# Windowed attention: mixing the values from the turned probabilities where they lie, instead of from a spread band

## The edit

The turned probabilities are read where they lie. A tile's partitions are then 32 keys of one window in each strip of 32, once for the window before and once for the own window; so the values are kept twice, as they are and shifted by 32 tokens (`v_before`, two DMA copies per sequence). Mixing becomes 240 products per sequence, each with 32 rows of values (64 features, the stationary side) and 32 columns of probabilities, in two parts of four windows each. A part writes the two banks of `wide`, one bank per window strip, and ScalarE copies both out at once. `band` and its zeroing go; the scores wait for the copies of the mixing out of `wide`; the output product now waits for its bank itself. The orders on TensorE, VectorE, GpSimd and ScalarE are written anew (ScalarE's is left out here; its pipeline is a stage shorter).

```diff
-MIXES = PAIRS // 2
+MIXES = 2
+MIX_WINDOWS = TILE_WINDOWS // MIXES
...
-        band = sb("band", [P, 2 * TILE_WINDOWS + 1, HEADS * WINDOW])
+        side = A_GROUPS * TOKENS
+        flat = sb("flat", [P, 4 * side])
+        v_before = [flat[:, i * half:(i + 1) * half].rearrange("p (t n) -> p t n", t=TILES) for i in range(2)]
...
-            def spread_band(tile):
-
-
-
-                for w in range(TILE_WINDOWS):
-                    wq = tile * TILE_WINDOWS + w
-                    src = slice(w * WINDOW, (w + 1) * WINDOW)
-                    sp.dma_start(band[src, wq + tile, :], probs_t[src, tile, 1, :]).then_inc(band_ready[tile], 16)
-                    if wq > 0:
-                        key_tile, key_w = divmod(wq - 1, TILE_WINDOWS)
-                        dst = slice(key_w * WINDOW, (key_w + 1) * WINDOW)
-                        sp.dma_start(band[dst, wq + key_tile, :], probs_t[src, tile, 0, :])\
-                          .then_inc(band_ready[tile], 16)
+            def shift_values(layer, seq, odd, place):
+
+                n = layer * SEQS + seq
+                sp.wait_ge(v_ready, nth(n, TILES, TILES - 1))
+                if place not in (0, 1):
+                    sp.wait_ge(mixed, nth(n - 2, MIXES, MIXES - 1))
+                sp.dma_start(v_before[odd][WINDOW:P, :, :], v_sb[odd][0:P - WINDOW, :, :]).then_inc(v_shifted[odd], 16)
+                sp.dma_start(v_before[odd][0:WINDOW, 1, :], v_sb[odd][P - WINDOW:P, 0, :]).then_inc(v_shifted[odd], 16)
...
-                for tile in range(TILES):
-                    sp.wait_ge(probs_turned, nth(layer * SEQS, TILES, tile))
-                    spread_band(tile)
-                with nc.Fori(1, SEQS, engines=[sp.engine], hint_back_edge=True) as seq:
-                    n = layer * SEQS + seq
-                    for tile in range(TILES):
-                        sp.wait_ge(probs_turned, nth(n, TILES, tile))
-                        sp.wait_ge(mixed, nth(n - 1, MIXES, MIXES - 1))
-                        spread_band(tile)
+                for place in range(2):
+                    shift_values(layer, place, place % 2, place)
+                with nc.Fori(2, SEQS - 1, 2, engines=[sp.engine], hint_back_edge=True) as at:
+                    shift_values(layer, at, 0, None)
+                    shift_values(layer, at + 1, 1, None)
...
             def project(layer, seq, odd, place, u):
...
                 if u >= 2:
+                    pe.wait_ge(cos_done, nth(n, UNITS, u - 2))
                     pe.wait_ge(sin_done, nth(n, UNITS, u - 2))
...
             def scores(layer, seq, odd, place, tile):
...
-                    pe.wait_ge(lowered, nth(n - 1, TILES, TILES - 1))
+                    pe.wait_ge(att_ready, nth(n - 1, MIXES, MIXES - 1))
...
             def mix(layer, seq, odd, place, j):
 
+
                 n = layer * SEQS + seq
                 if j == 0:
-                    for tile in range(TILES):
-                        pe.wait_ge(band_ready[tile], nth(n, 1, 0) * (16 * BAND_COPIES[tile]))
-                    pe.wait_ge(v_ready, nth(n, TILES, TILES - 1))
-                    pe.wait_ge(attn_added, nth_of_used(n, 1, -1))
+                    pe.wait_ge(probs_turned, nth(n, TILES, TILES - 1))
+                    pe.wait_ge(v_shifted[odd], (n + 2 - odd) * (16 * SHIFT_COPIES // 2))
                 else:
                     pe.wait_ge(att_ready, nth(n, MIXES, j - 1))
-                cut = (TILE_WINDOWS + 1) * WINDOW
-                for i in range(2):
-                    pair = 2 * j + i
-                    for side in range(2):
-                        rows = slice(side * HEAD_DIM, (side + 1) * HEAD_DIM)
-                        at = (side * PAIRS + pair) * WINDOW
-                        feats = slice((2 * pair + side) * HEAD_DIM, (2 * pair + side + 1) * HEAD_DIM)
-                        mm(out_ps[rows, i * TOKENS:i * TOKENS + cut], v_sb[odd][:, 0, feats],
-                           band[:, 0:TILE_WINDOWS + 1, at:at + WINDOW], start=True, stop=False, skip_group_check=True)
-                        last = mm(out_ps[rows, i * TOKENS + P:(i + 1) * TOKENS], v_sb[odd][:, 1, feats],
-                                  band[:, TILE_WINDOWS + 1:, at:at + WINDOW], start=False, stop=True,
-                                  skip_group_check=True)
+                for pair in range(PAIRS):
+                    for tile in range(TILES):
+                        for block in range(2):
+                            for i in range(MIX_WINDOWS):
+                                w = j * MIX_WINDOWS + i
+                                rows = slice(w * WINDOW, (w + 1) * WINDOW)
+                                first = tile == 0 and w == 0
+                                if first and block == 0:
+                                    continue
+                                at = (pair * TILES + tile) * WINDOW
+                                for side in range(2):
+                                    feats = slice((2 * pair + side) * HEAD_DIM, (2 * pair + side + 1) * HEAD_DIM)
+                                    head = (side * PAIRS + pair) * WINDOW
+                                    last = mm(wide_half[i][side * HEAD_DIM:(side + 1) * HEAD_DIM, at:at + WINDOW],
+                                              (v_before if block == 0 else v_sb)[odd][rows, tile, feats],
+                                              probs_t[rows, tile, block, head:head + WINDOW],
+                                              start=first or block == 0, stop=block == 1, skip_group_check=True)
                 last.then_inc(mixed, 1)
 
             def unify(layer, seq, odd, place):
 
                 n = layer * SEQS + seq
                 pe.wait_ge(att_ready, nth(n, MIXES, MIXES - 1))
+                pe.wait_ge(attn_added, nth_of_used(n, 1, -1))
                 for pair in range(PAIRS):
                     product = mm(out_ps[:, 0:TOKENS], w_o_sb[:, pair, :], att_t[:, pair, :], start=pair == 0,
                                  stop=pair == PAIRS - 1)
...
@@ TensorE: attention_step @@
                 if on_d:
                     unify(*d)
                 if on_b:
-                    turn_unit(*b, 1, 0)
+                    turn_unit(*b, 0, 1)
                 if on_a:
                     project(*a, 1)
                 if on_b:
-                    turn_unit(*b, 1, 1)
-                if on_a:
-                    project(*a, 2)
-                if on_b:
-                    scores(*b, 0)
-                    turn_unit(*b, 2, 0)
+                    turn_unit(*b, 1, 0)
                 if place == SEQS + 1:
                     pe.wait_ge(in_ff, (layer + 1) * (16 * FF_LOADS))
                 if place == SEQS + 1:
...
                 if on_c:
                     mix(*c, 0)
                 if on_b:
+                    turn_unit(*b, 1, 1)
+                if on_a:
+                    project(*a, 2)
+                if on_b:
+                    turn_unit(*b, 2, 0)
+                if on_c:
+                    mix(*c, 1)
+                if on_b:
                     turn_unit(*b, 2, 1)
                 if on_a:
                     project(*a, 3)
                 if on_b:
                     turn_unit(*b, 3, 0)
-                if on_c:
-                    mix(*c, 1)
+                    scores(*b, 0)
+                    turn_unit(*b, 3, 1)
                 if on_a:
                     project_v(*a, 0)
                 if on_b:
-                    turn_unit(*b, 3, 1)
-                if on_c:
-                    mix(*c, 2)
-                if on_b:
                     scores(*b, 1)
                 if on_a:
                     turn_unit(*a, 0, 0)
-                if on_c:
-                    mix(*c, 3)
-                if on_a:
-                    turn_unit(*a, 0, 1)
                     project_v(*a, 1)
...
@@ ScalarE: take_out @@
                 if j == 0 and place != 0:
                     act.wait_ge(unified, nth(n - 1, 1, 0))
-                av(att_t[:, 2 * j:2 * j + 2, :], out_ps[:, :].rearrange("p (c n) -> p c n", c=2), ACT.Copy)\
+                cols = slice(j * MIX_WINDOWS * WINDOW, (j + 1) * MIX_WINDOWS * WINDOW)
+                av(att_t[:, :, :].rearrange("p c (t n) -> p (c t) n", t=TILES)[:, :, cols]
+                   .rearrange("p m (w i) -> p m w i", w=MIX_WINDOWS),
+                   wide[:, :].rearrange("p (w m i) -> p m w i", w=MIX_WINDOWS, i=WINDOW), ACT.Copy)\
                     .then_inc(att_ready, 1)
...
@@ GpSimd: attention_step @@
                     rotate(*a, 0)
-                    bound_squares(*a, 0)
                 if on_b:
                     scale_unit(*b, 3)
                 if on_a:
+                    bound_squares(*a, 0)
+                    rotate(*a, 1)
                     add_logarithms(*a, 0)
-                    rotate(*a, 1)
+                    bound_squares(*a, 1)
                     newton(*a, 0)
-                    bound_squares(*a, 1)
                     scale_unit(*a, 0)
```

(109 more changed lines are left out.)

## What the kernel has to compute

```python
for i in range(DEPTH):                        # 6 layers
    x = attn_layer(shift_tokens(x), Wqkv[i], q_scale[i], k_scale[i], Wo[i]) + x
    x = ffn_layer(shift_tokens(x), ln_g[i], ln_b[i], W1[i], b1[i], W2[i], b2[i]) + x

def attn_layer(x, Wqkv, qs, ksc, Wo):
    q, k, v = jnp.split(x @ Wqkv, 3, -1)      # by heads; q and k normed, scaled, rotated
    ...
    out = local_attention(q, k, v)
    return out.transpose(0, 2, 1, 3).reshape(b, n, INNER) @ Wo

def local_attention(q, k, v):                 # w = WINDOW = 32, nw = 8 windows
    bq = q.reshape(b, h, nw, w, d)
    bk2, bv2 = look(k), look(v)               # each window's own 32 rows behind those of the window before
    sim = jnp.einsum('bhwie,bhwje->bhwij', bq, bk2) * QK_SCALE
    sim = jnp.where(mask, -jnp.finfo(sim.dtype).max, sim)
    attn = jax.nn.softmax(sim, -1)
    return jnp.einsum('bhwij,bhwje->bhwie', attn, bv2).reshape(b, h, n, d)
```

## Where the time went without the edit

| what | value |
| --- | --- |
| median of three runs | 4103.73 us (4085.63 to 4109.85) |
| profiled execution | 4095.73 us, span 4093.9 us |
| busy: PE, DVE, POOL, ACT | 87%, 71%, 59%, 49% of the span |
| 1300 to 1420 us (settled steps) | PE 111.24, DVE 98.08, POOL 100.86, ACT 65.95 us busy of 120; granted clock 0.99 |
| chain that ended last, by engine | PE 53%, issue 15%, DVE 11%, SPq 8%, DMA 5%, ACT 4%, POOL 3% |
| copies into `band` | 1440, 64 KB each, 2.0 us from issue to landing |

### Profiler output for the unedited kernel

How to read it: one execution, slowest core, us unless ns; L and a number is a source line. 1 busy time by engine, 2 the same in 40 slices (tenths; PEclk the granted TensorE clock), 3 DMA queues, 4 the chain that set the end, 5 groups by cost and what they waited for, 6 DMA issues and landing times.

```text
span 4093.9 us, 112144 instructions
## 1 busy us (share of the span) xinstructions
PE 3541.3 (87%) x42918; PEld 2255.2 (55%) x43110; DVE 2901.0 (71%) x3073; ACT 2018.7 (49%) x3416; POOL 2400.0 (59%) x2565
## 2 busy tenths in 40 slices
PE   6999579998879997889997799988799988799986
PEld 4666346665446665356665366664466654466653
DVE  5554667887478885578884678884678874778856
ACT  4554345555445554445554455554455544455543
POOL 0000168786088884278883478881688861788841
PEclk9999789999899998999998999998999999999988
DMA  2000001111101111011111011111011110011110
GB/s 60 0 0 0 1 15 37 29 38 36 32 21 40 29 38 52 7 31 35 34 38 42 16 31 34 34 39 32 21 36 29 38 37 31 21 38 32 38 30 21
DMA packets 91096, 120.18 MB, mean 29 GB/s; under 512 B 24784, under 2 KB 42960, under 8 KB 90064
## 3 DMA queue, kind: packets, MB, share of 16 engines
q1 hardware_dynamic: 90832, 116.51, 10.9%
HBM read 19.95 MB, written 2.10 MB: 5 GB/s over the span
## 4 chain that ended last, share of the span: by engine, by line
PE 53%; issue 15%; DVE 11%; SPq 8%; DMA 5%; ACT 4%; POOL 3%; DVEq 1%; ACTq 0%; POOLq 0%
PE quad L552 8%; PE quad L562 7%; PE bank L619 6%; PE bank L598 6%; DMA band<-area_c 5%; SPq L270 5%; SPq L274 4%; PE bank L621 4%; PE wide L583 3%; PE wide L398 3%; DVE area_d L1403 3%; PE bank L736 3%; DVE area_c L1435 3%; PE quad L725 2%; PE wide L725 2%
## 5 line engine op out<-in xcount | busy, mean ns | idle before, releaser
L1151 POOL TENSOR_TENSOR area_d<-area_d 128x1024 f32<-128x1024 f32 x384 | 904.9, 2367 | 138.7 <-DVE area_d L1403 138.7
L552 PE MATMUL quad<-w_qkv_sb,shifted 128*128 128x512 f32 x1536 | 763.0, 622 | 38.3 <-DVE area_d L1403 23.1
L1387 DVE TENSOR_TENSOR area_d<-quad,table 128x1024 f32<-128x1024 f32 x384 | 469.9, 1224 | 408.3 <-PE bank L598 251.2
L1160 POOL TENSOR_TENSOR area_d<-area_d,rnorm 128x1024 f32<-128x1024 f32 x384 | 730.7, 1904 | 15.9 <-POOL area_d L1151 1.0
L906 ACT ACTIVATE squares<-quad 128x1024 f32<-128x1024 f32 x384 | 393.6, 1025 | 363.4 <-PE quad L552 363.4
L598 PE MATMUL bank<-ident_f,area_d 128*128 128x128 f32 x3072 | 504.1, 288 | 71.1 <-ACT area_c L935 46.7
L935 ACT ACTIVATE area_c<-bank 128x512 f32<-128x512 f32 x384 | 229.8, 598 | 619.6 <-PE bank L598 619.6
L598 PEld LDWEIGHTS bank<-ident_f,area_d 128*128 128x128 f32 x3072 | 364.2, 145 | 300.8 <-issue 181.3
L1403 DVE TENSOR_TENSOR area_d<-quad,table 128x1024 f32<-128x1024 f32 x384 | 466.2, 1214 | 0.0
L1378 DVE TENSOR_REDUCE sumsq<-squares 128x16 f32<-128x1024 f32 x384 | 455.4, 1202 | 11.6 <-ACT squares L906 11.3
L1166 POOL TENSOR_TENSOR area_a<-area_a,row_inv 128x1024 f32<-128x1024 f32 x192 | 365.7, 1904 | 151.8 <-DVE row_inv L1427 150.9
(11 more groups left out here) (132 smaller groups left out, 5764.9 us busy)
## 6 DMA issues: line engine op xcount, KB each, us to landing
band<-area_c SPq DMA_DIRECT2D x1440, 64.0 KB, 2.0
w_qkv_sb<-in_w_qkv SPq DMA_DIRECT2D x6, 1536.0 KB, 6.5
w_o_sb<-in_w_o SPq DMA_DIRECT2D x6, 512.0 KB, 7.3
resid<-in_x SPq DMA_DIRECT2D x4, 512.0 KB, 6.1
result<-resid SPq DMA_DIRECT2D x4, 512.0 KB, 3.2
w_sb<-in_w SPq DMA_DIRECT2D x6, 341.0 KB, 3.0
w_sb<-in_w SPq DMA_DIRECT2D x6, 192.0 KB, 3.0
scales_sb<-in_scales SPq DMA_DIRECT2D x6, 128.0 KB, 7.3
```

The costliest lines, as they stand in the source:

```text
L552: last = mm(unit_ps[u % 2][:, i * CHUNK:(i + 1) * CHUNK], shifted[odd][:, tile * P:(tile + 1) * P], w_qkv_sb[:, at:at + CHUNK], start=True ...
L1151: tt(rotated[:, u, :], rotated[:, u, :], by_sin[:, u % 2, :], ALU.add).then_inc(rotation_done, 1)
L1160: tt(unit, unit, rnorm[:, tile, side, :].unsqueeze(2).broadcast_to([P, HEADS, HEAD_DIM]), ALU.mult)\
L1387: tt(by_head(rotated[:, u, :]), by_head(unit_ps[u % 2]), table[:, tile, 2 * side, :].unsqueeze(1).broadcast_to([P, HEADS, HEAD_DIM]), ALU. ...
```

## A guess before measuring

TensorE was taken to bound the attention steps; 1.5 to 2.5 us saved, against 0.7 us or more of mixing and up to 1 us of waits, netted about minus 100 us over 96 steps: 4,000 us, range 3,890 to 4,240 us.

## Timing with the edit

Run time went up by 18.4%.

The kernel after takes 4853.02 us (median of 4 runs, 4837.87 to 4873.32), the kernel before beside it 4100.46 us. The ratio is 1.184 (95% interval 1.179 to 1.190): 753 us slower, or 7.8 us for each of the 96 sequences that pass an attention step (16 sequences, 6 layers).

The account below looks back on a forecast made before the run.

Parts of the forecast that it names:

- TensorE bounds the step.: Attention steps of the six layers: TensorE's records stand almost end to end, 29.7 us from one step's first mixing product to the next's.
- The band's copies and the wait for them go.: Attention step: fifteen copies a sequence, the wait and the slow records behind it disappear, some 1.5 to 2.5 us a step.
- The small products run at the pace of the scores, 11.5 ns a record, or somewhat slower; 5.5 us, perhaps 6 to 7.: Mixing on TensorE: 240 products, 480 records, take 5.5 us a step against 4.8 us before; 6 to 7 us possible.
- If loading the weights set the pace, 23 ns a record and 4,480 us.: Mixing rival: loading 64 columns doubles record time, mixing takes 11 us; about 4,480 us. Slower by over 1%: chance 0.26.
- The loop over the shared banks costs up to 1 us a step.: Scores and mixing share one pair of banks, making a loop through eviction, softmax and turn; up to 1 us new waits.
- the sum: Attention step: removed waits against added TensorE work and bank waits, net minus 0.5 to minus 1.5 us a step.
- a cost of the band: Behind the longest band wait, four products took 0.81 us, not 0.50; such slow records were counted in the 1.5 to 2.5 us gain.

## Looking back

### Why the prediction was wrong

The main cause of the measured outcome, 753 us more, is TensorE's clock. The new mixing is 240 products of 32 rows by 64 columns per sequence, in two stretches a step with no other work inside them. In the kernel after, 2.9 us into such a stretch, with TensorE busy all the time, the granted clock fell from 1.00 to 0.50, and the turn and the projection behind it ran at half speed too: a projection of four records took 3.57 us instead of 1.88 us. The next stretch of the same step brought the clock down again, 13 us after the last pause. The mean clock fell from 0.948 to 0.859. By these means, with 0.5 as the lower level, TensorE ran at half clock for 0.282 of 4853.8 us, 1,369 us, and before for 0.104 of 4093.9 us, 426 us. Since it bounds the step, half of the 943 us between is a cost: at most about 470 us of the 753. Counting only the half-clock time in which the traces show TensorE busy, 1,170 and 299 us, it is about 436 us.

That it is the kind of work, and not the time that it takes, a run shows in which three quarters of the small products were replaced by full-array and wide products that held TensorE at least as long (4.2 us a part instead of 3.5): it took 4,290 us with the clock at 0.959, 563 us less than the change. Of these 563 us the stops inside the mixing, which this run hardly has, explain at most 174, and shorter waits for the banks 21; by these numbers the clock is worth some 370 us or more (the replacement was longer work). That it isn't the stops that lower the clock, a run shows in which as many small products came from a loop: its stops in the mixing were 12 us instead of 174, and the clock was 0.861. Why the small products lower it was not measured, and no run parts their small shape from their great number; that they leave most of the array without work is a guess.

The Trainium skill ("TensorE: Matmul & The Clock Gate", "What's actually happening") says that the clock follows how busy the engine has been of late. The trace agrees that it follows recent work. The same page ("HAM oscillation — how this bites in real kernels") tells of falls behind pauses, and with each part cut into two pieces the clock fell behind a stop of 2.1 us; but with the small products in a loop it also fell behind 6.30 us of mixing and a turn in which the engine was busy for 6.29 us, and the measurement decides.

Point by point:

- "TensorE bounds the step." Right, and it is why the outcome is so large: VectorE, ScalarE and GpSimd have as much work as before, and the step grew from 29.7 to 37.4 us.
- "The band's copies and the wait for them go." Right: before, TensorE waited 201 us in all for the band, and now not at all.
- "The small products run at the pace of the scores, 11.5 ns a record, or somewhat slower; 5.5 us, perhaps 6 to 7." Mis-sized: 14.6 ns a record, 7.0 us at full clock, against 4.8 us of the old form. That is 2.2 us a step, 211 us in all, about what the wait for the band gave back.
- "If loading the weights set the pace, 23 ns a record and 4,480 us." The pace was not that slow at full clock. The direction was right for another reason.
- "The loop over the shared banks costs up to 1 us a step." About right: the scores' wait for the banks is 66.8 us over 96 steps, 0.7 us each. With three quarters of the small products left out and the same orders the kernel took 3,805 us, so the orders are not what costs.
- The step that failed: every duration was taken at full clock, because the settled steps of before ran at 0.99, and the sum has no term for a fall of the clock. In its place the runs show a clock that falls behind the small products, worth about 436 us, 4.5 us a step. The profile of before held the warning: behind a wait of 2.62 us the same four records (two products) took 0.81 us, not 0.50, and the granted clock was 0.50 there (1331.11 to 1332.80 us). That was read as a cost of the band, which the change removes, and not as a state that the new work could bring about itself.
- Not foreseen at all: the stops. The steps' code grew, 11.19 MB of instructions were fetched instead of 3.01 MB, and TensorE paused 145 times inside the mixing, 174 us in all. That the fetching causes the pauses is inferred from the two together and not shown: with a quarter of the small products 3.51 MB were fetched and the pauses were not among the large waits, but with each part in two pieces 11.19 MB were fetched too, and the pauses inside the mixing came to 34 us.

The terms together: 436 (clock) + 211 (pace) + 174 (stops) + 67 (banks) - 201 (band) = 687 us, close to the 753 measured; with the upper bound of 470 for the clock it is 721 us. The rest is not accounted for.

Left open: how the clock falls with the share of the array at work. Cutting each part into two pieces with projections between gave 4,717 us with the clock at 0.868, and twelve full-array products a step between the small ones gave 5,025 us at 0.869; both held the clock in some parts and lost it in others, and in the pieces the falls had short pauses close before them, 0.69 us in the step looked at.

### What to carry to other kernels

When large products on TensorE are replaced by many small ones, count not only their own time: look up the granted clock in the profile, and ask whether a long stretch of small products will take it down for the large products behind it. An engine that is busy in the profile is no proof of full speed; a sum of durations from rows at clock 0.99 holds only if the new kernel runs at 0.99. And products that grow many times in number (here from 32 to 240 a sequence) make the code of a loop grow too, and stops may come with it (here the link was inferred, not shown).

### What the runs showed of the hardware

- A stretch of 32-row by 64-column products in f32 brings the granted clock from 1.00 to 0.50 with no pause in it: after 2.9 us in the kernel after (and again 13 us after the last pause), after 6.3 us, a turn among them, where the small products came from a loop.
- Small products on 4 parts of the array (2 row strips, 2 column halves) started every 14.6 ns a record at full clock, with 64 columns loaded for each; the scores, on 8 parts with 32 columns loaded, start about every 11 ns (128 records from 1335.19 to 1336.60 us).
- A loop on TensorE around 60 small products a sequence, run four times, did not cut the fetching of instructions to that of the short kernel: 430 packets, against 214 with a quarter of the products and no loop, and 683 in the kernel after.
